# Where the scaled context of an attention layer lies while it waits for its addition

### What is the reference?

```python
# layer 0; q, k, v: (B, H, N, 64) from x @ W.T + b;  kc, vc: k, v cut into 8 chunks of 256 keys
scores = jnp.clip(einsum('bhnd,bhjcd->bhnjc', q, kc) / 8, -10, 10)
scores = where(mask == 0, -10, scores)
attn = softmax(scores, axis=-1)                  # over the 256 keys of each chunk
ctx = einsum('bhnjc,bhjcd->bhnd', attn, vc)      # summed over the 8 chunks
x = layernorm(x + layernorm(ctx @ Wo.T + bo + x) * gamma + beta)
# layer 1
e = leaky_relu(s_src[:, :, None] + s_dst[:, None], 0.2)
h = elu(einsum('bijh,bjhd->bihd', softmax(where(adj, e, -inf), axis=2), Wh))
out = layernorm(x + h)
```

### Which lines change?

A buffer `scaled` in SBUF, with two places, takes the scaled context of every chunk but the first. ScalarE writes there instead of back into the bank, and VectorE's addition reads from there. TensorE waits for the scaling (`s_sc`) of unit k-2, no longer for its addition (`s_add`), before it fills the bank again; ScalarE waits for the addition of unit k-2 before it fills a place again.

```diff
+SCALED = 2
...
+        scaled = sb("scaled", [P, SCALED, GT, D], F32)
...
                 if 2 <= k < UNITS - 2:
-                    pe.wait_ge(*((s_add, adds_until(k - 2)) if unit(k - 2)[1] else (s_sc, k - 1)))
+                    pe.wait_ge(s_sc, k - 1)
...
+                if c and k >= H + SCALED:
+                    act.wait_ge(s_add, adds_until(k - SCALED))
                 for t in range(GT):
-                    o = ps[:, context_bank(k), t * DV:t * DV + D]
-                    last = nc.scalar.activation(o if c else ctx0[:, g % 2, t, h * D:h * D + D], o, ACT.Copy,
+                    last = nc.scalar.activation(scaled[:, k % SCALED, t, :] if c else ctx0[:, g % 2, t, h * D:h * D + D],
+                                                ps[:, context_bank(k), t * DV:t * DV + D], ACT.Copy,
                                                 scale=rden[:, k % 4, t:t + 1])
...
                 acc = ctx0[:, g % 2, :, h * D:h * D + D]
-                o = ps[:, context_bank(k), 0:GT * DV].rearrange("p (t d) -> p t d", d=DV)[:, :, 0:D]
-                nc.vector.tensor_tensor(acc, o, acc, ALU.add).then_inc(s_add, 1)
+                nc.vector.tensor_tensor(acc, scaled[:, k % SCALED, :, :], acc, ALU.add).then_inc(s_add, 1)
```

### Where does the old version spend its time?

How to read it: one execution, slowest core, us unless ns; L and a number is a source line. 1 busy time by engine, 2 the same in 40 slices (tenths; PEclk the granted TensorE clock), 3 DMA queues, 4 the chain that set the end, 5 groups by cost and what they waited for, 6 DMA issues and landing times.

```text
span 573.5 us, 21545 instructions; the slowest of 8 cores (567.8 to 573.5 us)
## 1 busy us (share of the span) xinstructions
PE 505.0 (88%) x9166; PEld 418.9 (73%) x9166; DVE 478.6 (83%) x896; ACT 465.8 (81%) x931; POOL 286.3 (50%) x194
## 2 busy tenths in 40 slices
PE   3999999789877799889899887699999989999992
PEld 2677777567654568657568655597999989999992
DVE  0678988889899988989988899592989898999974
ACT  1488888798886798788997888865998998898693
POOL 0267557587996777998978898541000000000101
PEclk9999999999998899999999999897999999999997
DMA  7742434521322141222322111110010331110013
GB/s 197 178 121 53 134 77 127 150 67 50 103 74 74 58 128 39 77 75 76 113 76 75 39 39 39 37 40 1 4 59 23 100 89 39 41 24 20 4 40 110
DMA packets 32367, 41.13 MB, mean 72 GB/s; under 512 B 2768, under 2 KB 20880, under 8 KB 32272
## 3 DMA queue, kind: packets, MB, share of 16 engines
q1 hardware_dynamic: 30992, 39.23, 24.2%
q10 hardware_dynamic: 1280, 0.53, 0.4%
HBM read 29.23 MB, written 4.23 MB: 58 GB/s over the span
## 4 chain that ended last, share of the span: by engine, by line
PE 48%; DVE 20%; ACT 18%; issue 9%; DMA 3%; SPq 1%; DVEq 0%; POOL 0%; ACTq 0%; POOLq 0%
PE ps L936 12%; PE ps L888 9%; PE ps L869 8%; PE ps L941 7%; DVE room L1434 6%; ACT room L1034 5%; PE ps L812 5%; ACT room L1127 4%; ACT ps L1074 4%; PE ps L769 3%; DVE room L1488 2%; PE ps L773 2%; DVE room L1459 2%; DMA room<-room 2%; DVE edge L1239 2%
## 5 line engine op out<-in xcount | busy, mean ns | idle before, releaser
L607 POOL TENSOR_TENSOR room<-room 128x1024 f16<-128x1024 f32 x111 | 215.9, 1953 | 90.3 <-ACT room L1034 84.6
L888 PEld LDWEIGHTS ps<-room 128*128 128x128 bf16 (+1 forms) x4096 | 138.8, 99 | 62.6 <-issue 43.5
L1034 ACT ACTIVATE room<-room,consts 128x1024 f32<-128x1024 f32 x128 | 149.2, 1165 | 42.7 <-DVE room L1434 42.1
L888 PE MATMUL ps<-room 128*128 128x65 bf16 (+1 forms) x4096 | 145.4, 195 | 33.4 <-DVE room L1459 29.1
L936 PE MATMUL ps<-room 128*128 128x130 bf16 (+3 forms) x2048 | 166.7, 213 | 6.4 <-DVE room L1488 6.1
L1434 DVE SCALAR_TENSOR_TENSOR room<-ps,clip_hi 128x1024 f32<-128x1024 f32 x128 | 154.9, 1211 | 17.5 <-PE ps L869 16.1
L1127 ACT ACTIVATE room<-adj_in,ab 128x1024 bf16<-128x1024 f32 (+1 forms) x144 | 141.0, 1045 | 14.0 <-DVE room L1488 13.6
L936 PEld LDWEIGHTS ps<-room 128*128 128x128 bf16 x2048 | 129.9, 98 | 8.2 <-DVE room L1488 4.4
L941 PE MATMUL ps<-room,edge 128*128 128x65 bf16 (+1 forms) x1536 | 135.8, 193 | 0.0
L869 PE MATMUL ps<-room 128*128 128x512 f16 x512 | 133.0, 383 | 1.6 <-DMA room<-room 1.5
L941 PEld LDWEIGHTS ps<-room,edge 128*128 128x128 bf16 x1536 | 117.6, 97 | 0.0
(11 more groups left out here) (116 smaller groups left out, 478.9 us busy)
## 6 DMA issues: line engine op xcount, KB each, us to landing
adj_in<-adjT SPq DMA_DIRECT2D x32, 512.0 KB, 4.1
room<-room SPq DMA_DIRECT2D x32, 128.0 KB, 2.4
adj_in<-a_scratch SPq DMA_DIRECT2D x16, 256.0 KB, 3.4
xt_wh<-xT SPq DMA_DIRECT2D x4, 512.0 KB, 6.6
xk<-x SPq DMA_DIRECT2D x4, 512.0 KB, 4.8
x_scratch<-xk SPq DMA_DIRECT2D x4, 512.0 KB, 3.1
xt_wh<-x_scratch SPq DMA_DIRECT2D x4, 512.0 KB, 4.0
room<-room SPq DMA_DIRECT2D x28, 64.0 KB, 2.4
```

The lines of the kernel that those rows point to most:

```text
L607: nc.gpsimd.tensor_tensor(probs_lo[:, k % LOWS, :, :], probs[:, k % PROBS, :, :], probs_hi[:, k % PROBS, :, :], ALU.subtract).then_inc(s_l ...
L888: last = nc.tensor.matmul(ps[:, context_bank(k), t * DV:t * DV + width], p[:, slot, j, t * P:t * P + P], v[:, c, h, j, :], start=(j == 0 a ...
L1034: nc.scalar.activation(probs[:, k % PROBS, :, :], probs[:, k % PROBS, :, :], ACT.Exp, scale=0.125, bias=consts[:, 0:1]).then_inc(s_e0, 1)
```

### How long did it take before?

| | |
|---|---|
| time, median of 3 runs | 574.11 us (573.82 to 590.78) |
| the profiled execution's own time | 575.32 us |
| its span, slowest core | 573.5 us (cores 567.8 to 573.5) |
| busy over the span: TensorE matmul, VectorE, ScalarE, GpSimd | 505.0, 478.6, 465.8, 286.3 us |
| busy between 260 and 310 us, of 50 us: the same four | 47.04, 44.84, 46.79, 42.17 us |
| granted clock of TensorE, mean of this core | 0.979 |
| ScalarE scaling 128x64, mean of one: into PSUM, into SBUF (100 to 300 us) | 302 ns (x254, 57.6 us busy), 363 ns (x48, 11.6 us busy) |

### What happened to the run time?

Change in run time: +6.0%.

The kernel after takes 608.16 us as the median of 4 runs (607.81 to 621.68). Against the kernel before, the ratio is 1.0595, with a 95% interval of 1.0571 to 1.0619: slower by 34 us. All times and ratios behind this line are of undisturbed executions, since in others some cores of one die show a lower granted clock and take longer, whatever the kernel (619.9 us at 0.931 in one run of the kernel after, where a core of the same die took 605.0 us at 0.975). The profiled execution took 607.81 us, its span on the slowest core is 606.0 us.

A forecast was written before the change was run, and what follows sets the result against it. VectorE, busy 44.72 of 50 us, was taken to bind, so TensorE could gain little. Add waits of 53 us, minus 8 us for shorter adds, minus about 22 us idle time, leave 23 us: 597 us, range 577 to 620.

The forecast's parts named there:

- the one that was forecast: VectorE's add, reading both inputs from SBUF, and GpSimd's 1.96 us subtractions exclude each other; 53 us of VectorE on 82 adds.
- The row that carried the forecast: VectorE's own subtraction from SBUF, started at 276.88 us: 1.95 us for 1.08 us of work, ending 1.08 us after GpSimd's run.
- the size of the addition's cost in the sum: VectorE's adds: 53 us of waiting, minus 8 us for shorter adds, before idle time absorbs about 22 us.
- 82 additions "after 100 us": VectorE's adds taken to meet GpSimd's operations: 82 after 100 us, 53 us of VectorE in all.
- A wait of 0.65 us for each: VectorE's add waiting for GpSimd: 0.65 us, an estimate from about 0.8 us half way into an operation and 0.5 us seen.
- An addition that itself gets 0.1 us shorter: VectorE's add, estimated from 1.08 us for four times the elements: some 0.1 us shorter, minus 8 us.
- VectorE's idle time, which was to absorb about 22 us: VectorE's idle time, 5.28 of 50 us, absorbs about 22 us of the added waiting and leaves 23 us.
- The way in which it could have come out faster: VectorE's adds fall between GpSimd's operations, their waits vanish at no cost, about 558 us; chance of faster 0.1.

### Why was the prediction right in direction and too small?

The main cause is the one that was forecast. The change makes VectorE's addition read two inputs from SBUF, and such an addition doesn't run while a GpSimd operation that reads hundreds of columns from SBUF is under way: its mean time goes from 415 to 965 ns, 61.6 us more over 112 additions, and the kernel takes 34 us longer. 89 of the 112 end 0.26 to 0.30 us behind the end of a GpSimd operation. With the addition replaced by an operation of the same size that reads only one input from SBUF, the kernel took 574.6 us instead of 608.2; with the addition kept and GpSimd's subtractions replaced by writes of about the same total time, it took 573.6 us. Each takes the whole 34 us away from one side of the conflict. The other parts of the change don't account for it: ScalarE's write to SBUF alone gave a ratio of 1.0025 (0.9977 to 1.0072), and the kernel after, with TensorE waiting for the addition again as before, took 610.9 us.

The row that carried the forecast was one VectorE subtraction in the trace before, 1.95 us long, that ended 1.08 us behind a run of GpSimd's. This subtraction in the trace before (duration in ns, shortest/median/longest):

```profile
L1442 DVE TENSOR_TENSOR room<-room x17: 1187/1215/2215, 41.7 to 359.2; 128x1024 f16<-128x1024 f32 x17
```

The Trainium skill (SBUF — State Buffer, "Who interferes with whom") says that a VectorE instruction with two SBUF inputs contends with a GpSimd instruction that reads SBUF and not with one that only writes it. The runs agree in both halves: with writes in place of the subtractions, an addition that started inside a memset of GpSimd's took 0.42 us, one that started inside a multiplication ended 0.28 us behind it.

The step that failed is the size of the addition's cost in the sum. The sum put 53 us of waiting on VectorE and took 8 us off for a shorter addition, 45 us in all; the additions grew by 61.6 us. So it came to 23 us, and 34 us were measured. Term by term:

- The wait was put on 82 additions "after 100 us". This count was off most. In the kernel before, 82 start between 100 and 350 us, 21 ahead of that and 9 behind, as the additions run on to 364 us. All 112 are exposed: the 20 that start before 100 us in the kernel after already take 854 ns at the median, though GpSimd is less busy there. The 30 that were left out are worth some 16 us at 0.55 us each.
- A wait of 0.65 us for each. It is 0.55 us (965 against 415 ns). This term was too large, and in part made up for the first: 112 x 0.55 is 62 us, against the 53 us forecast.
- An addition that itself gets 0.1 us shorter, 8 us in all. It doesn't: the shortest addition from SBUF takes 405 ns, the shortest from the bank 402. The 0.1 us came from taking the 1.08 us for the whole work of an operation four times as large, and a quarter of that for the addition. That left out the part that doesn't shrink with the size. The 1.08 us are not the whole work either: the shortest of these subtractions takes 1.19 us.
- VectorE's idle time, which was to absorb about 22 us. It fell from 56.5 to 34.0 us over layer 0, by 22.4 us, so the size held. Part of that is luck: the 22 us were all the idle time of some 210 us (5.28 of every 50), while 34.0 us stayed idle in the layer and 5.9 of the 22.4 us went before 100 us.

With the measured terms, 62 us less 22 us less some 7 us in VectorE's other rows and overlaps give 33 us. The 7 us are what is left over and not a measurement of their own.

The way in which it could have come out faster, that the addition's wait vanishes and TensorE gets its waits back at about 558 us, missed in its number as well, for which no working was given. Where the addition really waits for nothing (the one-input operation in its place), the kernel takes 574.6 us and the earlier release has gained nothing that can be seen. TensorE's wait of 29.1 us for the addition turned into 20.2 us for the scaling and 5.5 us for VectorE's clip. The scaling needs the sums inverted, and VectorE inverts them behind the addition of the unit ahead, so the bank probably comes free hardly earlier than it did; this is read from the order of the work, and no run shows it by itself. Putting the inversion ahead of the one-input operation didn't help (578.2 us): VectorE then waited 16.2 us for the sums instead of 8.1. Cutting 26 us of work from VectorE gained about 5 us. This fits a layer in which no one engine holds the pace by itself: with the one-input operation TensorE, VectorE and ScalarE are busy for 88, 90 and 86% of the time between 100 and 300 us, and the wait taken from TensorE showed at its next dependence. Which change would turn the earlier release into time stays open.

### What carries over to other kernels?

Before an operand of VectorE is moved from PSUM to SBUF, count how many SBUF inputs the instruction then has and how much of that time GpSimd spends reading SBUF: an operand in PSUM kept this addition at 0.41 us beside a GpSimd that was busy four fifths of the time. The count of inputs doesn't settle it for every operation, as the clip bounds in the next section show, so look up how each kind behaves beside GpSimd in the trace. The sign in a trace is an operation of fixed size whose shortest time is normal, whose median is far above it, and whose end follows the end of GpSimd's operation by a fixed time (here 0.28 us). And when a wait is to be removed, look one link further for what the engine will then wait for: here it was the scaling, which hung on the same VectorE order.

### What did the runs show of the hardware?

ScalarE's scaling of 128x64 elements took 332 ns on average into SBUF, with nothing else changed, and 303 ns into PSUM in the kernel before. The Trainium skill (ScalarE: Activation LUTs, "Step-by-step: what each stage is for") says that PSUM is the faster place for ScalarE to write; the runs agree, by 29 ns, which cost nothing here.

VectorE's making of the clip bounds reads one SBUF input, and its time varies widely as well. In the kernel after:

```profile
L1277 DVE TENSOR_SCALAR clip_hi<-edge x16: 388/638/2023, 12.1 to 363.4; 128x1024 bf16<-128x1024 bf16 x16
```

It is no effect of the change, as the kernel before has 390/892/1707 ns. There, one that started at 163.52 us inside a subtraction of GpSimd's took 1.71 us and ended 0.29 us behind it. It waits for a GpSimd that only writes, too: with memsets in place of the subtractions, one that started at 248.24, inside a memset that ended at 248.70, took 0.75 us and ended 0.29 us behind that. So an operation with one SBUF input can be held up by GpSimd, and even by its writing. The reduction of 128x256 elements, on the other hand, stayed within 397 to 422 ns beside the same GpSimd work as in the kernel after. What parts these two no run here isolates.
